# Stacking the bf16 parts of queries and keys with three transfers of 48, 32 and 16 partitions

### What is the reference?

```python
def attention(x, img, mask, ...):
    q, k_word, v_word = split(x @ c_attn_w + c_attn_b, 3)
    k = concat([img @ uk_w.T + uk_b, k_word]);  v = concat([img @ uv_w.T + uv_b, v_word])
    scores = einsum("bhqd,bhkd->bhqk", q, k) / sqrt(16)
    scores = where(kj <= qi + 1, scores, -10000.0) + mask
    return einsum("bhqk,bhkd->bhqd", softmax(scores), v) @ c_proj_w + c_proj_b

def recurrence(h, z, W, b, alpha):            # 256 steps in order
    for t in range(256):
        gate = sigmoid(h @ Wh.T + z[:, t] @ Wz.T + b)
        h = tanh(h * (1 - alpha) + gate * z[:, t])
        hs[:, t] = h

x = x + attention(x, cond, mask, ...)
x = x + recurrence(cond, x, W, b, alpha)
```

### Which lines change?

`PAIRS` is put in another order, so that pairs with the same query part stand together; the key parts then run 0,1,2, then 0,1, then 0. The scratch tensors in DRAM are laid out by quarter, part, dimension and head. A stack is read with three transfers, of 48, 32 and 16 partitions: for keys the source is the first three, two or one parts, for queries one part is read three, two or one times by a broadcast. In a query stack the row of one partition is 16 KB contiguous on both sides; in a key stack the pieces are 1032 bytes as before. A store is three transfers, one a part, where it was one. The bytes are the same. The shift rows are issued as before.

```diff
-PAIRS = [(0, 0), (0, 1), (1, 0), (1, 1), (0, 2), (2, 0)]
+PAIRS = [(0, 0), (0, 1), (0, 2), (1, 0), (1, 1), (2, 0)]
+RUNS = [(0, 3), (3, 2), (5, 1)]
...
-        scr = {"k": dram("scr_k", [3, E, TB, B * KP], BF16), "q": dram("scr_q", [3, E, TB, B * P], BF16)}
+        scr = {"k": dram("scr_k", [QUARTERS, 3, D, H, HALF * KP], BF16),
+               "q": dram("scr_q", [QUARTERS, 3, D, H, NQ], BF16)}
...
-                eng.wait_ge(s[f"q_stored{2 * tb + hf}"], 16 * EC)
+                eng.wait_ge(s[f"q_stored{2 * tb + hf}"], 48 * EC)
...
-                width = NQ if kind == "q" else HALF * KP
-                to = scr[kind][:, m * P:(m + 1) * P, tb, hf * width:(hf + 1) * width]
+                heads = slice(m * H // EC, (m + 1) * H // EC)
                 done = f"q_stored{2 * tb + hf}" if kind == "q" else f"kq_stored{key_split(n) % 2}"
-                sp.dma_start(to.rearrange("i p n -> p i n"), parts_of(n)).then_inc(s[done], 16)
+                for i in range(3):
+                    sp.dma_start(scr[kind][2 * tb + hf, i, :, heads].rearrange("d h n -> h d n"), parts_of(n)[:, i]
+                                 ).then_inc(s[done], 16)
...
-                for i in pairs:
-                    pq, pk = PAIRS[i]
-                    src = scr[kind][pk if kind == "k" else pq, :, tb, cols].rearrange("(h d) n -> d h n", d=D)
-                    to = slice(i * D, (i + 1) * D)
-                    dst = Kst[to, tb, :, cols] if kind == "k" else Qbuf[w % 3][to]
+                for first, count in RUNS:
+                    pq = PAIRS[first][0]
+                    to = slice(first * D, (first + count) * D)
+                    if kind == "k":
+                        dst, src = Kst[to, tb, :, cols], scr["k"][w, 0:count].rearrange("i d h n -> (i d) h n")
+                    else:
+                        dst = Qbuf[w % 3][to].rearrange("p h n -> p (h n)")
+                        src = scr["q"][w, pq:pq + 1].rearrange("i d h n -> i d (h n)").to_broadcast([count, D, H * NQ])
                     sp.dma_start(dst, src).then_inc(s[f"stack_{kind}{w}"], 16)
...
-                wait_once(f"stack_q{w}", 96)
+                wait_once(f"stack_q{w}", 16 * len(RUNS))
```

More of the change, by code:

```diff
@@ L305, in wait_stored @@
             if kind == "q":
-                eng.wait_ge(s[f"q_stored{2 * tb + hf}"], 16 * EC)
+                eng.wait_ge(s[f"q_stored{2 * tb + hf}"], 48 * EC)
             else:
-                eng.wait_ge(s[f"kq_stored{key_split(n) % 2}"], 16 * (key_split(n) // 2 + 1))
+                eng.wait_ge(s[f"kq_stored{key_split(n) % 2}"], 48 * (key_split(n) // 2 + 1))
         def slot_before(n):
@@ L488, in store_split, with stack @@
                 sp.wait_ge(s["kq_low"], n + 1)
-                width = NQ if kind == "q" else HALF * KP
-                to = scr[kind][:, m * P:(m + 1) * P, tb, hf * width:(hf + 1) * width]
+                heads = slice(m * H // EC, (m + 1) * H // EC)
                 done = f"q_stored{2 * tb + hf}" if kind == "q" else f"kq_stored{key_split(n) % 2}"
-                sp.dma_start(to.rearrange("i p n -> p i n"), parts_of(n)).then_inc(s[done], 16)
-            def stack(kind, tb, hf, pairs=range(len(PAIRS))):
+                for i in range(3):
+                    sp.dma_start(scr[kind][2 * tb + hf, i, :, heads].rearrange("d h n -> h d n"), parts_of(n)[:, i]
+                                 ).then_inc(s[done], 16)
+            def stack(kind, tb, hf):
                 w = 2 * tb + hf
@@ L843, in ring @@
                 _, _, duo, h0, nh = RING[n]
-                wait_once(f"stack_k{2 * qb}", 96)
-                wait_once(f"stack_k{2 * qb + 1}", 96)
-                wait_once(f"stack_q{w}", 96)
+                wait_once(f"stack_k{2 * qb}", 16 * len(RUNS))
+                wait_once(f"stack_k{2 * qb + 1}", 16 * len(RUNS))
+                wait_once(f"stack_q{w}", 16 * len(RUNS))
                 wait_once(f"ones_q{w}")
@@ L1504, in _ @@
                     first_z(m, i)
-            dve.wait_ge(s["stack_k0"], 96)
-            dve.wait_ge(s["stack_k1"], 96)
+            dve.wait_ge(s["stack_k0"], 16 * len(RUNS))
+            dve.wait_ge(s["stack_k1"], 16 * len(RUNS))
             dve.wait_ge(s["mask_stacked0"], 16)
```

### Where does the old version spend its time?

How to read it: one execution, slowest core, us unless ns; L and a number is a source line. 1 busy time by engine, 2 the same in 40 slices (tenths; PEclk the granted TensorE clock), 3 DMA queues, 4 the chain that set the end, 5 groups by cost and what they waited for, 6 DMA issues and landing times.

```text
span 527.2 us, 19854 instructions
## 1 busy us (share of the span) xinstructions
PE 438.7 (83%) x7601; PEld 331.9 (63%) x7601; DVE 336.2 (64%) x1733; ACT 212.5 (40%) x971; POOL 63.7 (12%) x114
## 2 busy tenths in 40 slices
PE   5699998689839999999999998999999976664644
PEld 3356674234528777888888877878778854553433
DVE  3356661786416888897879887565767665555553
ACT  3543661240015454225555532466563334333330
POOL 7111130020100101020110101110010030101000
PEclk9969987985658999999999999999999975555556
DMA  8685979939994001100010001000001101100002
GB/s 249 134 100 168 111 95 146 149 87 126 128 115 47 7 25 30 40 7 3 4 26 10 21 24 27 3 4 26 9 22 24 23 1 42 41 2 2 2 2 80
DMA packets 33057, 28.50 MB, mean 54 GB/s; under 512 B 8436, under 2 KB 31027, under 8 KB 32963
## 3 DMA queue, kind: packets, MB, share of 16 engines
q1 hardware_dynamic: 32675, 27.09, 30.3%
q0 software_dynamic: 288, 0.15, 0.2%
HBM read 19.22 MB, written 7.85 MB: 51 GB/s over the span
## 4 chain that ended last, share of the span: by engine, by line
PE 56%; issue 16%; DVE 14%; ACT 7%; DMA 5%; POOL 1%; SPq 0%; DVEq 0%; POOLq 0%; ACTq 0%
PE pG L1039 12%; PE pG L1019 8%; PE pV L933 5%; PE pP L866 4%; PE pS L916 3%; PE pG L997 3%; DMA Qst<-shift_parts 3%; PE pP L748 3%; PE pS L956 3%; DVE pA L1563 2%; PE pS L910 2%; DVE w_rec L1557 2%; PE pA L748 2%; PE pG L944 2%; ACT pA L1249 1%
## 5 line engine op out<-in xcount | busy, mean ns | idle before, releaser
L1039 PE MATMUL pG<-H,wh_parts 128*128 128x8 f16 x3060 | 128.9, 168 | 42.5 <-ACT H L1254 37.8
L1039 PEld LDWEIGHTS pG<-H,wh_parts 128*128 128x128 f16 x3060 | 113.0, 99 | 65.5 <-ACT H L1254 55.2
L1249 ACT ACTIVATE pA<-pG 128x16 f32<-128x16 f32 x256 | 43.0, 168 | 152.2 <-PE pG L1039 120.0
L1563 DVE TENSOR_TENSOR_SCAN pA<-pA,w_rec 128x32 f32<-128x32 f32 x256 | 59.0, 231 | 68.4 <-ACT pA L1249 64.5
L1557 DVE SCALAR_TENSOR_TENSOR w_rec<-Hf,leak,w_rec 128x8 f32<-128x8 f32 x512 | 97.9, 233 | 0.0
L1254 ACT ACTIVATE H<-pA 128x16 f16<-128x16 f32 x256 | 47.1, 184 | 85.5 <-DVE pA L1563 85.5
L1550 DVE TENSOR_TENSOR H<-Hf,H 128x16 f16<-128x16 f32 x255 | 48.6, 191 | 49.2 <-ACT Hf L1260 47.5
L1019 PE MATMUL pG<-wh_parts 128*128 128x256 f16 (+2 forms) x490 | 74.4, 262 | 0.9 <-issue 0.9
L663 POOL TENSOR_SCALAR w_rec<-xT 128x128 f32<-128x128 f32 x32 | 21.1, 679 | 285.4 <-ACT Hf L1260 207.2
L1397 DVE CUSTOM_DVE_ANT_0 masked<-pP,causal_qk 128x193 bf16<-128x193 f32 (+1 forms) x128 | 49.0, 383 | 1.2 <-PE pP L866 0.6
L1208 ACT ACTIVATE region<-pS 128x512 f32<-128x512 f32 x80 | 48.3, 603 | 0.1
(11 more groups left out here) (236 smaller groups left out, 605.7 us busy)
## 6 DMA issues: line engine op xcount, KB each, us to landing
Kst<-scr_k SPq DMA_DIRECT2D x24, 258.0 KB, 10.3
scr_k<-region SPq DMA_DIRECT2D x8, 387.0 KB, 4.8
Qst<-scr_q SPq DMA_DIRECT2D x12, 256.0 KB, 14.2
att_inv<-scr_inv SPq DMA_DIRECT2D x48, 64.0 KB, 2.1
out<-region SPq DMA_DIRECT2D x8, 256.0 KB, 2.2
scr_q<-Qst SPq DMA_DIRECT2D x4, 384.0 KB, 8.1
xin<-scr_q SPq DMA_DIRECT2D x6, 256.0 KB, 9.9
xin<-in_x SPq DMA_DIRECT2D x2, 512.0 KB, 4.2
```

The lines of the kernel that those rows point to most:

```text
L1039: last = pe.matmul(dst, wh_parts[:, w, k, m * P:(m + 1) * P], part[:, prev, k * B:(k + 1) * B], start=False, stop=True, skip_group_check=True)
L1249: act.activation(gate[:, t % 2, :, 1], pG[:, g % 2, st * STEP:(st + 1) * STEP], ACT.Tanh, scale=unscale).then_inc(s["gate_ready"], 1)
L1563: dve.tensor_tensor_scan(arg[:, t % 2].rearrange("p a b -> p (a b)"), gate[:, t % 2].rearrange("p a b -> p (a b)"), pair.rearrange("p a b ...
```

### What were the times without the change?

| | before |
|---|---|
| profiled execution | 529.05 us, span 527.2 us |
| PE (TensorE) busy | 438.7 us, 83% |
| DVE (VectorE) busy | 336.2 us, 64% |
| ACT (ScalarE) busy | 212.5 us, 40% |
| DMA packets | 33057, 28.50 MB; 31027 of them under 2 KB |
| key stacks `Kst<-scr_k` | 24 transfers of 258.0 KB, median 10.3 us to landing |
| query stacks `Qst<-scr_q` | 12 transfers of 256.0 KB, median 14.2 us |
| query stacks `xin<-scr_q` | 6 transfers of 256.0 KB, median 9.9 us |
| stores `scr_k<-region` | 8 of 387.0 KB, median 4.8 us |
| stores `scr_q<-Qst` | 4 of 384.0 KB, median 8.1 us |
| issue of stack `k3` | starts at 116.51 us |
| issue of the last two stores | starts at 119.57 us |
| issue of stacks `q2` and `q3` | start at 134.71 and 137.59 us, the latter's six issues take 7.55 us |
| issue of the shift rows of quarter 1 | 139.4 to 140.6 us, landed at 154.94 us |

### What happened to the run time?

New time over old: 1.0381, so slower.

The changed kernel took 548.79 us (median of 4 runs, 546.46 to 556.37) where the kernel before, with one run more, took 529.61 us. The ratio is 1.0381 with a 95% interval of 1.0262 to 1.05: it is slower by 3.8%, and the forecast was 520 us. The ratio leaves out, of either kernel, the runs more than 1.5% above its fastest, so it is not quite the quotient of the two medians.

What follows compares the result with a forecast made beforehand. The prediction took the chain of waits over PE, DVE and ACT to bound the start, with one stack-related wait of 9.19 us for shift rows. Taking 8 us off gave 527.9 - 8 = 520 us, range 515 to 528 us.

Steps and rivals of the forecast that it cites:

- spreads each transfer over more partitions: Query stacks: 16 KB rows and transfers over more partitions were to move the same bytes at 180 GB/s or more, from 138.
- The sum that cleared the way by 146 us: Ahead of the shift rows: 5.3 MB moved in 38 us; at 180 GB/s or more all done by about 146 us.
- No other wait on the path is for a stack.: Path up to the recurrence: only the shift-row wait was held to depend on stacks, so the gain ends at 9.2 us.
- The wait for the shift rows: PE idle 9.19 us after the preparations end at 145.8 us, until quarter 1's shift rows land; faster stacks would remove it.
- The gain that was there: Time off the kernel from the shift-row wait: 9.2 us in full, about 5 us with half, 8 us likeliest.
- The way to the slow side: Shift packets wait behind 16 KB pieces and triple stores delay stacks; shift rows land 3 us later: 531 us.

### Why was the prediction wrong?

**The main cause.** A query stack was read with a source whose outermost dimension is a repeat of 3 or 2. By the DMA share such transfers ran on about 3 of the 16 transfer engines: a share of 0.18 and 67 to 68 GB/s from 155 to 175 us, where the kernel before, with six transfers a stack of 16 partitions each, had shown shares of 1.14 to 1.16. The last transfer of the stack for quarter 2 took 32.0 us to land, and PE stood idle 22.5 us for it. With the same three transfers of 48, 32 and 16 partitions and 16 KB rows, but a source that leads with 48 or 32 rows (each transfer reads different parts once, so that the kernel computes other scores and serves for the time alone), the wait was 3.7 and 2.3 us in two traces, the share 1.04 and 1.03, and the ratio to the kernel before 0.9956 (0.9821 to 1.0091). With six transfers of 16 KB rows and one part each, which leave the scores as they are, the wait was 6.4 us and the time 536.5 us beside 532.4 for the kernel before. With a source that leads with 3 or 2 parts and repeats nothing, the wait was 22.0 us and the ratio 1.0475. This agrees with the rule of the Trainium skill, "DMA: Bandwidth & Descriptors", section "Why a DMA increments its semaphore by 16 and not by 1", by which the number of engines in use divides the slowest dimension of both sides. Stack q1 was read in the same way: behind it the issues of the next key stores held SyncE for 19.8 us (6.8 us where the source leads with 48 or 32 rows), and key stack k2 left at 99.1 us instead of 88.6; by key stack k3 that lag had gone (121.9 us, and 121.6 with the source that leads with 48 or 32 rows).

**The failed step: "spreads each transfer over more partitions", hence 180 GB/s or more.** The prediction looked at the destination, 48 partitions, and took it that all engines would share the work. It did not look at the source side, whose outermost dimension the diff gives as `count`. Taken alone, the thought had something to it. Spread over all engines, transfers of 48, 32 and 16 partitions with 16 KB rows moved at 171 and 173 GB/s (140 to 155 us), where the 1 KB pieces of the kernel before moved at 113; with 16 KB rows on 16 partitions each it was 129, so more of the gain goes with the partitions than with the rows. The 180 GB/s was not reached.

**The sum that cleared the way by 146 us** (5.3 MB in 38 us is 138 GB/s; at 180 GB/s it would take 29) did not hold by its own rows either. The kernel before moved 123 GB/s from 116.5 to 154.9 us, since stack q3 was not all in by then. And stack q2 cannot leave before the stores have landed: from 133 to 136 us the share was 0.16. An estimate from these rows: the two stacks, 3.1 MB issued from 134.7 us on, take 17 us at 180 GB/s, until 152 us, which leaves most of the wait. The two windows of the kernel before:

```profile
116.51:154.94 38.43, 26.20 (x139) 14.87 (x138) 16.66 (x100) 1.69 (x5) 2.12 (x4) 0.63 1.03 123
...
133.00:136.00 3.00, 3.00 (x16) 1.35 (x16) 1.03 (x8) 0.00 (x0) 0.00 (x0) 0.50 0.16 52
```

**"No other wait on the path is for a stack."** This was read from a trace in which stack q2 came in time, and taken as true for the changed kernel. Quarter 2's maxima need the stack at step 6 of the recurrence. Once the shift rows come sooner, step 6 comes 13.7 us sooner too, and q2 has that much less time. Even on all engines it came 2.3 to 6.4 us late in three traces.

**The wait for the shift rows: gone, but by luck.** It was 9.2 us, and the forecast was that faster stacks would clear the way. In fact the stacks were issued behind the shift rows: at 139.4 us, where the shift rows left from 137.8 us on; before, the first stack left at 134.7 and the shift rows at 139.4 us. The shift rows landed within 3.8 us. With queries stored and stacked as before and the keys alone changed, the stack left first again (134.3 against 135.2 us), the shift rows took up to 13.8 us and PE's wait was 10.0 us. Fast stacks issued ahead of the shift rows were not tried. The later issue has two parts. Key stack k3 had left 5.4 us later already (121.9 against 116.5 us). From there to stack q2 it took 17.6 us, where the kernel before took 18.2 and the one with single query stores 15.6; that stretch ends with the last stores of queries, six transfers issued over 6.9 us, the last of which took 9.5 us to land. Their destination leads with 8 heads, and from 134 to 137 us, with hardly anything else in flight, the share was 0.55 at 186 GB/s, near 8 of 16 engines:

```profile
134.00:137.00 3.00, 2.08 (x16) 1.48 (x17) 2.06 (x15) 0.00 (x0) 0.00 (x0) 1.00 0.55 186
```

No run changed that dimension alone.

**The gain that was there was handed back by the clock.** The prediction took up to 9.2 us off the wait for as much off the time. With the wait for q2 cut to 3.7 us, the kernel was 10.7 us ahead of the one before at step 7, and 0.7 us at step 20. Steps 7 to 20 took 29.9 us at a granted clock of 0.5 (1.2 GHz), where the kernel before ran them in 19.9 us at 1.0 (2.4 GHz). Of the 10 us lost, 2.1 are an idle stretch of PE ahead of step 8 for which the profile shows no releaser; such a stretch, of 2.1 to 4.5 us, stands there in four traces (twice with the source that leads with 48 or 32 rows, once with six transfers of 16 KB rows, once with the keys alone changed), and its cause stays open. In the changed kernel steps 7 to 30 took 8.4 us more than before, most of that at half clock. This term is not a fixed one: in another execution with the same transfers the full clock came back at 181 us and not at 206, and step 20 started 5.3 us sooner. In the kernel before, the clock was low from 120 to 140 us and from 147 to 161 us, the second time mostly in the idle stretch, where it cost little, and was full from there until 400 us. Why it fell when it did in each kernel, and how much of the scatter of 20 us between runs is its doing, stays open.

**The way to the slow side**, small shift packets behind 16 KB pieces and triple stores that delay the stacks, for 531 us, named the wrong mechanism and a size far too small: the stack left 4.7 us later (139.4 against 134.7 us), and with the stores kept in three transfers but the short leading dimension gone the time was at the level of before. The key part of the change alone has a ratio of 1.0047 (1.0002 to 1.0091).

### What carries over to other kernels?

Look at the outermost dimension on both sides of a transfer, and at a DMA share far under 1 while somebody waits for one: a share near 3/16 says that three engines carry it. Here a broadcast that leads with 3 or 2 copies cost a wait of 22.5 us, and six separate transfers of 16 partitions one of 6.4; put the large dimension outermost or read the copies one by one. And when a wait is taken away, look for the next consumer that comes earlier by as much, and at the clock that PE is granted behind it, before the gain is booked.

### What did the runs show of the hardware that was not expected?

- Two stacks whose transfers lead with 3 or 2 on the source side ran at 67 to 69 GB/s together, whether the source repeats or not. On about 3 engines that is an estimated 22 GB/s each, where the same 16 KB rows moved 171 GB/s at a share of 1.04, or 11 each, and the 1 KB pieces of the kernel before 113 GB/s, or 7 each.
- Small transfers from GpSimd's queue, issued behind SyncE's stacks, landed after 14.3 and 13.8 us; issued ahead of them, within 3.1 to 3.8 us.
- The granted clock stayed at 0.5 from 175 to 203 us in the changed kernel, while PE was busy without a gap; in another execution with the same transfers it was back at 1.0 at 181 us.
- Pieces of 1 KB written in the access pattern did not reach the chip where both sides were contiguous over 16 KB: the packet counts were those of 16 KB rows (28,432 and 28,433 packets).
